# The last stage of an eight-core conv sequence: band products in fp32r, halos of two images together, last samples stored there

## The chip, the cores and the metric

One Trainium2 chip, all eight cores, float32 data. Times are device microseconds of the slowest core; "us" below is always that.

## What is computed

An image batch x (32 images, 16 channels, 64 x 64) goes through four layers. The first is a patch and window attention block. The second (L1) samples each channel at nine displaced places per pixel: `conv(x, W_ref)` gives the displacements, `grid_sample` with bilinear weights gives `samp`, and

```python
out = jnp.einsum('bhwck,ck->bhwc', scr, W_ws) + b_ws      # 9 places k per channel
return out.transpose(0, 3, 1, 2) + x
```

The last two (L2, L3) are the same residual block, two 3 x 3 convolutions of 16 to 16 channels each:

```python
out = jax.nn.relu(conv2d_same(x, w1, b1))
return conv2d_same(out, w2, b2) + x
```

So the end of the program is four convolutions on each image: relu, sum with the block's input, relu, sum.

## The kernel before, in words

`program` runs its stages one after the other, each a block in which the five engines have a program of their own and which ends when all of them have finished. The last three matter here.

**`offset_planes`** computes the displacements of this core's two channels for all 32 images. SP also loads all constants of the later stages there (`Ready.loads`, L1290), among them `conv_band` (128 x 4 x 3 x 128 floats, 768 KB) and `conv_halo` (384 KB), between two loads of x_in.

**`sample_and_weigh`** runs over 32 pairs of images (2 channels x 16 pairs), each of 34 steps. TensorE spreads the coordinates (L1767, L1771), picks lines (L1805) and folds (L1826); ScalarE makes the distances (L1862), POOL the near weights (L1972), VectorE the products (L1873). One centre tile a pair goes through L1857. SP stores the samples of pair q-1 during pair q (`store`, L1676 to L1688): the centre, eight half fields of `value_off`, eight of `value_sym`, a wait for these sixteen, then four small stores for the places that the fields' last rows share. A pair's values exist only after it: VectorE's `copy_values`, `side_values` and `split_values` (L1912, L1919, L1923).

The samples lie in DRAM as one flat array. A *unit* is 8 image rows of one of this core's four images, all channels: 4 x 128 pixels with 16 x 9 samples each, taken as they lie in that array. There are 32 units, 8 an image. Weighing one means: SP loads it (L1698), POOL multiplies by W_ws (L1981, two halves), VectorE sums over the places (L1946, four parts), TensorE transposes (L1791), VectorE adds the bias and the residual into `mixed_image` (L1952). From pair 17 on (`DELAY`) one unit is weighed per pair, in the order of the units: 0 to 14. After the last pair SP stores it (`store(PAIRS - 1)`) and waits for everything, inside this block.

**`finish_images`** does the rest: units 15 to 31 (`weighed_early` is 15) and 16 convolutions. `mixed_image` holds an image as 128 lanes = 8 row phases x 16 channels, with 10 row groups x 66 columns. `phase_lane(r)` puts phase r at lane r % 2 x 64 + r // 2 x 16, so phase 0 is at lane 0 and phase 7 at lane 112. A convolution is then a *band* (the rows that lie in the same group: a 128 x 128 matrix for each of three column taps) and a *halo* (the row above phase 0 and the row below phase 7, a neighbouring group: 128 x 32 matrices, output lanes 0 to 31 and 96 to 127). All of it is float32, into one PSUM bank `acc`, of which there are four. `CONVS` orders them: layers 0 to 3 of images 0 and 1, alternating, then of images 2 and 3. After convolution k TensorE transposes two units (`UNITS_AFTER`, L2136). ScalarE makes relu outputs (L2167), VectorE sums (L2198), unit sums (L2191) and finished units (L2181); POOL multiplies units (L2124), each two ahead of the sums at most (`since(pool, sums_done, n - 1)`). Engines wait in the order in which their program is written. The convolution's matmuls are:

```python
for dx in range(TAPS):                                        # L2149, band
    pe.matmul(a[:], band[:, layer, dx, :], t[:, i, 1:1 + GROUP_ROWS, dx:dx + SIDE], ...)
for dx in range(TAPS):                                        # L2152 and L2154, halo
    pe.matmul(a[0:QUARTER, :], halo[:, layer, 0, dx, :], t[:, i, 0:GROUP_ROWS, dx:dx + SIDE], ...)
    last = pe.matmul(a[FULL - QUARTER:FULL, :], halo[:, layer, 1, dx, :], t[:, i, 2:2 + GROUP_ROWS, dx:dx + SIDE], ...)
```

A float32 matmul of 512 columns shows as two records in the trace.

## Time and profile before

| | us |
|---|---|
| runs of the kernel: median of 3 (lowest, highest) | 2737.48 (2735.57, 2942.56) |
| the profiled execution | 2744.64 |
| its span, from the first to the last instruction of the slowest core (core 7) | 2742.9 |
| spans of the eight cores | 2692.5 to 2742.9 |
| last stage of core 7, from SP's first load to the end of the span | 2643.78 to 2742.9 |

The profile is of one execution on its slowest core. PE is TensorE's matmuls, PEld its weight loads, DVE VectorE, ACT ScalarE, POOL GpSimd, SP SyncE; a "q" behind the name means the DMAs that the engine issues. Busy times overlap between engines, so they don't add up to the span; what sets the end is read from waits and from the timeline. The profiled execution is 7.2 us above the median of the runs.

### The profile page before, as it was taken

The page shows a single profiled execution, that of the slowest core. Times are in us where ns is not written, and L with a number is a line of the kernel's source. Part 1 is how long each engine was busy: PE and PEld are TensorE (multiplying, and loading weights), DVE is VectorE, ACT ScalarE, POOL GpSimd, SP SyncE. Part 2 cuts the span into 40 slices and gives each one's busy share as a digit, 9 for nine tenths or more (in the row PEclk, how much of TensorE's full clock was granted, in tenths as well). Part 3 has the DMA queues.
Part 4 walks back from the last instruction along what each step waited for, and adds up shares of the span by engine and source line. Part 5 has one row for each costly group of instructions (what it writes and reads, how often), then busy time and mean ns, then how long its engine had stood idle before and what let it go on. Part 6 is the DMA issues. An engine that isn't in the chain of part 4 may idle for free. (4 is left out here: it accounts for less than half of the span.)

```text
span 2742.9 us, 53125 instructions; the slowest of 8 cores (2692.5 to 2742.9 us)
## 1 busy us (share of the span) xinstructions
PE 2493.4 (91%) x20484; PEld 1323.2 (48%) x20484; DVE 1637.6 (60%) x2588; ACT 1450.0 (53%) x1782; POOL 905.6 (33%) x1248
## 2 busy tenths in 40 slices
PE   1888889999999969889968499999999999999969
PEld 0333348888888848677832133333333333333322
DVE  7143316666655656555645466666666777777742
ACT  2243432222212223333313599999999999999920
POOL 1111111100001100000033466666666666666631
PEclk9999999999999989999989699999999999999989
DMA  7898870222211468999569221111111111111121
GB/s 214 261 302 275 296 217 13 54 46 43 44 39 39 135 151 236 220 256 258 166 145 300 91 38 26 26 26 27 26 25 31 36 35 35 35 36 36 32 64 42
DMA packets 234994, 300.20 MB, mean 109 GB/s; under 512 B 113732, under 2 KB 183512, under 8 KB 215768
## 3 DMA queue, kind: packets, MB, share of 16 engines
q1 hardware_dynamic: 202968, 251.54, 32.6%
q10 hardware_dynamic: 25600, 23.55, 3.2%
q0 software_dynamic: 6176, 21.72, 3.0%
q8 instruction: 164, 2.69, 0.4%
q14 instruction: 86, 0.70, 0.1%
HBM read 249.05 MB, written 46.68 MB: 108 GB/s over the span
## 5 line engine op out<-in xcount | busy, mean ns | idle before, releaser
L1862 ACT ACTIVATE smp_away<-smp_t 128x1024 int32<-128x1024 f32 (+1 forms) x1056 | 1008.2, 1012 | 64.1 <-PE smp_t L1771 44.8
L1873 DVE SCALAR_TENSOR_TENSOR smp_picked<-smp_away,smp_line 128x512 f32<-128x512 int32 x1024 | 657.7, 683 | 320.6 <-PE smp_line L1805 314.3
L1972 POOL TENSOR_SCALAR smp_near<-smp_away 128x512 f32<-128x512 int32 (+1 forms) x1056 | 672.2, 639 | 392.3 <-ACT smp_away L1862 372.0
L1805 PE MATMUL smp_line<-smp_near,ready_image 64*64 64x512 f32 (+1 forms) x4352 | 546.6, 576 | 1.6 <-DVE smp_picked L1873 0.5
L1767 PE MATMUL smp_t<-ready_coords,ready_spread 64*64 64x512 bf16 x2048 | 406.3, 390 | 39.8 <-PEq L37 38.1
L1771 PE MATMUL smp_t<-ready_coords,ready_spread 64*64 64x512 bf16 x2048 | 402.2, 390 | 0.0
L1826 PE MATMUL smp_value_ps<-smp_picked,ready_fold 128*32 128x256 f32 x4096 | 327.2, 391 | 0.8 <-DVE smp_picked L1873 0.8
L671 PE MATMUL att_proj<-feats_coarse,att_w_coarse 128*128 128x512 f32 x768 | 306.0, 398 | 8.3 <-DMA att_bias_rows<-in_conv_w_b_dram 8.3
L673 PE MATMUL att_proj<-feats_fine,att_w_coarse 128*128 128x512 f32 x768 | 300.2, 391 | 0.0
L672 PE MATMUL att_proj<-feats_coarse,att_w_fine 128*128 128x512 f32 x768 | 299.7, 390 | 0.0
L1767 PEld LDWEIGHTS smp_t<-ready_coords,ready_spread 64*64 64x64 bf16 x2048 | 112.9, 105 | 378.4 <-issue 185.3
L316 PE MATMUL fr_v_ps<-fr_slots,fr_wx 128*128 128x512 f32 x512 | 235.4, 613 | 37.4 <-ACT fr_wx L361 23.2
L1120 ACT ACTIVATE late_rows_coarse<-late_rows 128x2048 fp32r<-128x2048 f32 x60 | 113.6, 1913 | 225.3 <-PE exp_acc L1068 121.3
L896 POOL TENSOR_TENSOR att_w_fine<-w_ring,att_w_coarse 128x1024 fp32r<-128x1024 f32 x24 | 58.5, 2440 | 492.8 <-ACT att_w_coarse L755 492.8
L860 DVE SCALAR_TENSOR_TENSOR att_conv<-att_v_pad,att_tap,att_conv 128x480 f32<-128x480 f32 (+1 forms) x256 | 214.9, 839 | 9.0
L1826 PEld LDWEIGHTS smp_value_ps<-smp_picked,ready_fold 128*32 128x32 f32 x4096 | 80.6, 108 | 288.7 <-issue 249.7
L1153 DVE TENSOR_TENSOR late_rows_fine<-late_rows,late_rows_coarse 128x2048 fp32r<-128x2048 f32 x60 | 136.3, 2291 | 122.3 <-ACT late_rows_coarse L1120 122.3
L316 PEld LDWEIGHTS fr_v_ps<-fr_slots,fr_wx 128*128 128x128 f32 x512 | 96.7, 195 | 166.1 <-issue 116.0
L671 PEld LDWEIGHTS att_proj<-feats_coarse,att_w_coarse 128*128 128x128 f32 x768 | 144.9, 189 | 37.1 <-DMA att_bias_rows<-in_conv_w_b_dram 9.1
L673 PEld LDWEIGHTS att_proj<-feats_fine,att_w_coarse 128*128 128x128 f32 x768 | 144.6, 188 | 31.3
L672 PEld LDWEIGHTS att_proj<-feats_coarse,att_w_fine 128*128 128x128 f32 x768 | 145.0, 189 | 28.4
L1805 PEld LDWEIGHTS smp_line<-smp_near,ready_image 64*64 64x64 f32 x4352 | 144.0, 131 | 29.0 <-DVE smp_picked L1873 20.8
(214 smaller groups left out, 2793.4 us busy)
## 6 DMA issues: line engine op xcount, KB each, us to landing
fr_slots<-in_Wv_w_dram SPq DMA_DIRECT2D x64, 1024.0 KB, 7.6
late_rows<-in_Wout_w_dram SPq DMA_DIRECT2D x64, 1024.0 KB, 8.7
planes<-off_out ACTq DMA_DIRECT2D x8, 1536.0 KB
ready_coords<-planes SPq DMA_DIRECT2D x256, 48.0 KB
attended<-exp_lines ACTq DMA_DIRECT2D x32, 264.0 KB, 14.6
off_x_in<-attended SPq DMA_DIRECT2D x16, 528.0 KB
w_ring<-in_pool_pixels_dram SPq DMA_DIRECT2D x16, 512.0 KB, 5.2
fr_x<-in_tokens_dram POOLq DMA_DIRECT2D x16, 512.0 KB, 9.3
```

The source lines that it names most:

```text
L316: last = pe.matmul(v_ps[j][:], wx[g % WX_RING][:, c, :], slots[k % RING][:, at:at + COLS], start=g == 0 and c == 0, stop=g == GROUPS - 1 a ...
L671: pe.matmul(proj[a][:], w_coarse[a][:, c, :], feats_coarse[:, j, c, :], start=c == 0, stop=False)
L672: pe.matmul(proj[a][:], w_fine[a][:, c, :], feats_coarse[:, j, c, :], start=False, stop=False)
L673: last = pe.matmul(proj[a][:], w_coarse[a][:, c, :], feats_fine[:, j, c, :], start=False, stop=c == KC - 1)
L860: link(dve.scalar_tensor_tensor(acc, src, tap[:, t:t + 1], acc, ALU.mult, ALU.add))
L1767: pe.matmul(t[half * SIDE:(half + 1) * SIDE, 0, :], spread[0:XROW, 0, half * SIDE:(half + 1) * SIDE], pixels[0:XROW, at * n:(at + 1) * n], ...
L1771: last = pe.matmul(t[half * SIDE:(half + 1) * SIDE, 1, :], spread[XROW:FULL, 0, i * SIDE:(i + 1) * SIDE], pixels[XROW:FULL, k * n:(k + 1) ...
L1805: last = pe.matmul(line[half * SIDE:(half + 1) * SIDE, 0:n], image[slot][i * SIDE:(i + 1) * SIDE, :], rhs, start=True, stop=True)
L1826: last = pe.matmul(value_ps[r * QUARTER:(r + 1) * QUARTER, at], fold[:, row, :], picked[(2 * g + i) % (2 * GROUP)][:, e * HALF:(e + 1) * H ...
L1862: act.activation(away[step % AWAY_RING][:, :, 0:n], t_ps[s][:, :, 0:n], ACT.Abs, scale=ONE).then_inc(away_done, 1)
L1873: dve.scalar_tensor_tensor(to, by, ONE, line, ALU.subtract, ALU.mult).then_inc(picked_done, 1)
L1972: pool.tensor_scalar(near[w % X_RING][:, 0:n], away[step % AWAY_RING][:, 0, 0:n], -1.0 / ONE, 1.0, ALU.mult, ALU.add).then_inc(weight_done, 1)
```

## The change

- The band is made in fp32r: input and taps are each split into a rounded part (`x_coarse`, `taps_coarse`, by ScalarE) and the remainder (`x_fine`, `taps_fine`, by VectorE; taps of layers 1 to 3 by POOL), and three products of them replace the float32 one.
- Images 1 and 3 have their 64-lane halves swapped (`phase_lane(r, swapped)`; the host rolls the output back). The halos stay float32 but take only the 64 lanes that hold the neighbour, so those of an even and an odd image use output lanes 0, 96, 64 and 32. TensorE's program now goes by pairs of images, with the twelve halo matmuls between the even image's band and most of the odd one's.
- The tap constants (128 x 4 x 2 x 3 x 160 floats) are no longer loaded in the offset stage but by SP at the end of sampling; so are the residual lines of the late units.
- Units are weighed in the order in which the pairs complete them (`unit_order`): 22 of them in sampling, from pair 10 on (`FIRST_AT`), and ten (22, 17, 19, 21, 23 of image 2, 24, 26, 28, 30, 31 of image 3) in the last stage; all of images 0 and 1 are there when it begins. Unit 22 can be loaded before the last pair is stored, the other nine only after.
- The last pair's samples are stored in the last stage, half of the fields by SP and half by POOL.

The diff, cut to its core:

```diff
-def weighed_early():
-    per_channel = BATCH // PAIR
-    return OWN_CH * per_channel - (per_channel + 1)
+def last_pair_of(u):
+    each = UNIT * 128 * TERMS // PIX
+    return max(n // (PLACES * BATCH) * (BATCH // PAIR) + n % BATCH // PAIR for n in range(u * each, (u + 1) * each))
+def unit_order():
+    return sorted(range(OWN * (SIDE // 8)), key=last_pair_of)
+def first_unit_at():
+    return last_pair_of(unit_order()[0]) + 2
+def weighed_late():
+    return unit_order()[OWN_CH * (BATCH // PAIR) - first_unit_at():]
...
-            return q - DELAY if q >= DELAY else None
+            return q - FIRST_AT if q >= FIRST_AT else None
...
             pairs(sp, body)
-            store(PAIRS - 1)
-            samples_written(PAIRS)
+            sp.dma_start(ready.conv_taps[:], conv_taps).then_inc(taps_loaded, 16)
+            for n, u in enumerate(weighed_late()):
+                sp.dma_start(last_of.x_in[:, n].rearrange("p r w -> p (r w)"), unit_lines(residual, u)).then_inc(last_of.x_loaded, 16)
+            samples_written(PAIRS - 1)
+            for n, u in enumerate(weighed_late()):
+                if last_pair_of(u) < PAIRS - 1:
+                    sp.dma_start(last_of.taken[:, n], unit_samples(samples, u)).then_inc(last_of.taken_loaded[n], 16)
...
+                at = ORDER[u]
+                swapped = at // UNITS % 2
                 for r in range(TWO):
+                    to = (r + swapped) % TWO * UNIT_P
...
+        UNITS_AFTER = {1: [0], 5: [1, 2], 6: [3, 4], 7: [5, 6]}
+        UNITS_AFTER = [UNITS_AFTER.get(k, []) for k in range(len(CONVS))]
+        BETWEEN = {8: [7, 8, 9]}
...
+            b, c = images(LAST_PAIR)
+            sp.dma_start(samples[c, FIELD, b, :].rearrange("b (h w) -> h b w", w=SIDE), last_of.centre_v[:]).then_inc(rest_stored, 16)
+            for r in range(GROUP):
+                for s in range(2):
+                    sp.dma_start(half_fields(samples, b, c, r, 0)[s], lanes(last_of.value_off, r, s)).then_inc(off_stored, 16)
+            sp.wait_ge(off_stored, LAST_PAIR * OFF + OFF // 2)
+            sp.wait_ge(sym_stored, OFF // 2)
+            for m in range(FIELD):
+                sp.dma_start(samples[c, m, b, 0:SIDE],
+                             last_of.value[m * QUARTER + USED:m * QUARTER + USED + PAIR, 0:SIDE]).then_inc(rest_stored, 16)
+            sp.wait_ge(rest_stored, (LAST_PAIR + 1) * REST)
+            for n, u in enumerate(LATE):
+                if last_pair_of(u) == LAST_PAIR:
+                    sp.dma_start(taken[:, n], unit_samples(samples, u)).then_inc(taken_loaded[n], 16)
...
+            b, c = images(LAST_PAIR)
+            for r in range(GROUP):
+                for s in range(2):
+                    pool.dma_start(half_fields(samples, b, c, r, FIELD + 1)[s], lanes(last_of.value_sym, r, s)).then_inc(sym_stored, 16)
+            for n in range(len(LATE)):
+                if 1 + n < LAYERS:
+                    pool.wait_ge(taps_coarse_done, n + 2)
+                    pool.tensor_tensor(taps_fine[:, n + 1], taps[:, n + 1, :, :, 0:FULL], taps_coarse[:, n + 1].bitcast(F32), ALU.subtract
+                                       ).then_inc(taps_split_late, 1)
+                pool.wait_ge(taken_loaded[n], 16)
...
+            KINDS = ((taps_coarse, x_coarse), (taps_fine, x_coarse), (taps_coarse, x_fine))
+            def begin(k, layer, i):
+                pe.wait_ge(coarse_done, SPLIT.index((layer, i)) + 1)
                 if layer:
-                    wait_finished(pe, layer - 1, i)
+                    wait_whole(pe, layer - 1, i)
+                    pe.wait_ge(pads_zero, 4)
+                    since(pe, taps_split_late, layer)
                 else:
-                    since(pe, unit_done, (i + 1) * UNITS - FIRST)
-                if k >= RING:
-                    wait_finished(pe, *CONVS[k - RING])
-                a, t = acc[k % RING], source[layer]
+                    pe.wait_ge(taps_split, 1)
+                if k >= RING and CONVS[k - RING][0] == LAYERS - 1:
+                    pe.wait_ge(y_done, FINAL.index(CONVS[k - RING][1]) + 1)
+            def whole(layer, i):
+                pe.wait_ge(fine_done, SPLIT.index((layer, i)) + 1)
+            def band(k, layer, i, kind, dx, start, stop):
+                w, t = KINDS[kind]
+                return pe.matmul(acc[k % RING][:], w[:, layer, i % 2, dx, 0:FULL], t[:, i, 1:1 + GROUP_ROWS, dx:dx + SIDE],
+                                 start=start, stop=stop, skip_group_check=True)
+            def edges(k, layer, i, dx, stop):
+                for row, shift in ((0, 0), (ROW_PHASES - 1, 2)):
+                    near = phase_lane(ROW_PHASES - 1 - row, i % 2) // SIDE * SIDE
+                    to = phase_lane(row, i % 2) // QUARTER * QUARTER
+                    last = pe.matmul(acc[k % RING][to:to + QUARTER, :], taps[near:near + SIDE, layer, i % 2, dx, FULL:],
+                                     source[layer][near:near + SIDE, i, shift:shift + GROUP_ROWS, dx:dx + SIDE],
+                                     start=False, stop=stop, skip_group_check=True)
+                return last
+            for k in range(0, len(CONVS), 2):
+                (layer, i), (_, j) = CONVS[k:k + 2]
+                begin(k, layer, i)
+                for kind in range(2):
+                    for dx in range(TAPS):
+                        band(k, layer, i, kind, dx, kind == 0 and dx == 0, False)
+                whole(layer, i)
                 for dx in range(TAPS):
-                    pe.matmul(a[:], band[:, layer, dx, :], t[:, i, 1:1 + GROUP_ROWS, dx:dx + SIDE],
-                              start=dx == 0, stop=False, skip_group_check=True)
+                    band(k, layer, i, 2, dx, False, False)
+                for n in BETWEEN.get(k, []):
+                    turn(n)
+                begin(k + 1, layer, j)
+                band(k + 1, layer, j, 0, 0, True, False)
                 for dx in range(TAPS):
-                    pe.matmul(a[0:QUARTER, :], halo[:, layer, 0, dx, :], t[:, i, 0:GROUP_ROWS, dx:dx + SIDE],
-                              start=False, stop=dx == TAPS - 1, skip_group_check=True)
-                    last = pe.matmul(a[FULL - QUARTER:FULL, :], halo[:, layer, 1, dx, :],
-                                     t[:, i, 2:2 + GROUP_ROWS, dx:dx + SIDE],
-                                     start=False, stop=dx == TAPS - 1, skip_group_check=True)
+                    last = edges(k, layer, i, dx, dx == TAPS - 1)
+                    edges(k + 1, layer, j, dx, False)
                 last.then_inc(conv_done, 1)
-                for u in UNITS_AFTER[k]:
-                    turn(u)
+                for n in UNITS_AFTER[k]:
+                    turn(n)
+                for kind in range(3):
+                    if kind == 2:
+                        whole(layer, j)
+                    for dx in range(TAPS):
+                        if kind or dx:
+                            last = band(k + 1, layer, j, kind, dx, False, kind == 2 and dx == TAPS - 1)
+                last.then_inc(conv_done, 1)
+                for n in UNITS_AFTER[k + 1]:
+                    turn(n)
...
+                act.activation(taps_coarse[:, layer], taps[:, layer, :, :, 0:FULL], ACT.Copy).then_inc(taps_coarse_done, 1)
+            def coarse_image(i):
+                since(act, unit_done, units_of(i))
+                act.activation(x_coarse[:, i], x[:, i], ACT.Copy).then_inc(coarse_done, 1)
+            act.wait_ge(taps_loaded, 16)
+            coarse_image(0)
+            coarse_taps(0)
+            coarse_image(1)
+            for layer in range(1, LAYERS):
+                coarse_taps(layer)
+            for k, (layer, i) in enumerate(CONVS):
+                if layer == LAYERS - 1:
+                    if i < early:
+                        coarse_image(early + i)
+                    continue
+                if layer % 2 == 0:
+                    act.wait_ge(conv_done, k + 1)
+                    act.activation(rows(inner, i), image(acc[k % RING]), ACT.Relu, bias=bias[:, layer:layer + 1]
+                                   ).then_inc(inner_done, 1)
+                wait_whole(act, layer, i)
+                act.activation(rows(x_coarse, i), rows(block_out if layer % 2 else inner, i), ACT.Copy).then_inc(coarse_done, 1)
...
+            fine_image(0)
+            dve.wait_ge(taps_coarse_done, 1)
+            dve.tensor_tensor(taps_fine[:, 0], taps[:, 0, :, :, 0:FULL], taps_coarse[:, 0].bitcast(F32), ALU.subtract).then_inc(taps_split, 1)
+            fine_image(1)
...
+                    whole_output(k)
+                for n in UNITS_AFTER[k]:
+                    finish_unit(n)
+                if layer < LAYERS - 1:
+                    fine_output(k)
+                elif i < early:
+                    if i == 0:
+                        for n in UNITS_AFTER[k + 1]:
+                            sum_unit(n)
+                    else:
+                        fine_image(early)
+                        for n in BETWEEN[k + 1]:
+                            sum_unit(n)
+                        for n in BETWEEN[k + 1]:
+                            finish_unit(n)
+                        fine_image(early + 1)
+                    continue
+                for n in UNITS_AFTER[k + 1] if k + 1 < len(CONVS) else []:
+                    sum_unit(n)
```

New constants: for each layer `conv_taps` holds both lane orders, and behind the 128 band columns 32 halo columns, in which the lanes of one half feed the upper edge and those of the other half the lower. `coarse_image` copies all 10 x 66 columns of an image, `fine_image` subtracts over the same; `fine_output` and the copy beside it take the 8 x 64 inner ones.

## Rows read from the trace of the kernel before

**Rows 1.** The page: TensorE's busy time, share of the span, instructions.
```profile
PE 2493.4 (91%) x20484; PEld 1323.2 (48%) x20484; DVE 1637.6 (60%) x2588; ACT 1450.0 (53%) x1782; POOL 905.6 (33%) x1248
```

**Rows 2.** Timeline, 2614 to 2652: start us, us, engine, line, operation, [idle before].
```profile
2614.90 5.68 SPq L1671 DMA_DIRECT2D ready_side<-signs  x8
...
2627.59 0.69 DVE L1923 SCALAR_TENSOR_TENSOR smp_value_off<-smp_value,smp_value_sym 128x512 f32<-128x512 f32 x1
...
2628.98 5.11 SPq L1684 DMA_DIRECT2D samples<-smp_value_off  x8
...
2643.78 0.40 SPq L2108 DMA_DIRECT2D fin_taken<-samples  x1
...
2645.25 5.49 PE L2149 MATMUL fin_acc<-ready_mixed_image,ready_conv_band 128*128 128x512 f32 x6 [19.18 <-DVE fin_block_out L2174]
...
2648.85 4.21 POOL L2124 TENSOR_TENSOR fin_terms<-fin_taken,ready_w_all 128x576 f32<-128x576 f32 x3 [28.43 <-DMA fin_taken<-samples]
```

**Rows 3.** Windows, middle of the hole: busy us of each engine, PEclk, DMA share, GB/s.
```profile
2632.00:2636.00 4.00, 0.00 (x0) 0.00 (x0) 0.00 (x0) 0.00 (x0) 0.00 (x0) 0.50 0.10 25
```

**Rows 4.** Chain of waits in the last stage: start us, us, what.
```profile
2645.25 5.49 PE fin_acc L2149 x6
...
2706.23 2.77 PE fin_acc L2149 x6
...
2710.41 0.42 PE fin_acc L2152
2710.84 0.42 PE fin_acc L2152
...
2711.70 2.77 PE fin_acc L2149 x6
...
2739.12 0.75 DVE fin_y L2198
```

**Rows 5.** Timeline of the expand stage, 1199 to 1203.
```profile
1199.66 0.39 PE L1082 MATMUL exp_own<-late_w_coarse,late_x_coarse 128*128 128x512 f32 x1
...
1202.61 0.39 PE L1083 MATMUL exp_own<-late_w_coarse,late_x_fine 128*128 128x512 f32 x1
```

**Rows 6.** Timeline of sampling, the fold's matmuls.
```profile
2580.84 0.64 PE L1826 MATMUL smp_value_ps<-smp_picked,ready_fold 128*32 128x256 f32 x8
```

**Rows 7.** Groups by line, whole span: count | busy us, mean ns | idle before.
```profile
L1153 DVE TENSOR_TENSOR late_rows_fine<-late_rows,late_rows_coarse 128x2048 fp32r<-128x2048 f32 x60 | 136.3, 2291 | 122.3 <-ACT late_rows_coarse L1120 122.3
...
L896 POOL TENSOR_TENSOR att_w_fine<-w_ring,att_w_coarse 128x1024 fp32r<-128x1024 f32 x24 | 58.5, 2440 | 492.8 <-ACT att_w_coarse L755 492.8
...
L354 ACT ACTIVATE feats_coarse<-fr_full 128x512 fp32r<-128x512 f32 x32 | 20.1, 629 | 1.0
```

**Rows 8.** The page's DMA issues: count, KB each, us to landing.
```profile
fr_slots<-in_Wv_w_dram SPq DMA_DIRECT2D x64, 1024.0 KB, 7.6
...
w_ring<-in_pool_pixels_dram SPq DMA_DIRECT2D x16, 512.0 KB, 5.2
```

**Rows 9.** Groups by line and shape, 2640 to 2743.
```profile
L2124 POOL TENSOR_TENSOR fin_terms<-fin_taken,ready_w_all 128x576 f32<-128x576 f32 x17 | 24.1, 1429 | 44.9 <-DMA fin_taken<-samples 42.7 <-DVE fin_sums L2191 2.1
...
L2191 DVE TENSOR_REDUCE fin_sums<-fin_terms 128x64 f32<-128x576 f32 x17 | 12.1, 749 | 6.9 <-POOL fin_terms L2124 6.7
...
L2181 DVE SCALAR_TENSOR_TENSOR ready_mixed_image<-fin_turned,ready_b_col,fin_x_in 64x64 f32<-64x64 f32 x34 | 9.4, 277 | 14.0 <-PE fin_turned L2136 13.5
...
L2167 ACT ACTIVATE fin_inner<-fin_acc,ready_conv_bias 128x512 f32<-128x512 f32 x8 | 5.5, 690 | 103.6 <-PE fin_acc L2154 103.6
```

**Rows 10.** Centre tiles of sampling: pairs 1 to 16, then 18 to 31.
```profile
L1857 ACT ACTIVATE smp_centre_u<-smp_t x16: 271/271/272, 1608.1 to 2108.9; 64x128 f32<-64x128 f32 x16
...
L1857 ACT ACTIVATE smp_centre_u<-smp_t x14: 271/271/271, 2176.1 to 2614.7; 64x128 f32<-64x128 f32 x14
```

**Rows 11.** The offset stage: timeline of TensorE, windows.
```profile
1452.55 53.41 PE L1320 MATMUL off_raw<-off_x_in,off_band 128*32 128x512 f32 x480 [7.13 <-DMA off_x_in<-attended]
...
1400.00:1540.00 140.00, 87.28 (x768) 24.34 (x768) 73.56 (x67) 35.74 (x56) 57.98 (x30) 0.82 0.85 246
```

More of the change, by code:

```diff
@@ L1450, in images, with __init__, sb, half_fields @@
     return slice(q % in_channel * PAIR, (q % in_channel + 1) * PAIR), q // in_channel
-def weighed_early():
-    per_channel = BATCH // PAIR
-    return OWN_CH * per_channel - (per_channel + 1)
+def last_pair_of(u):
[7 more added lines that the diff above has]
+    return unit_order()[OWN_CH * (BATCH // PAIR) - first_unit_at():]
+class Last:
+    def __init__(self, nc, ctx):
+        def sb(n, shape):
+            return ctx.enter_context(nc.sbuf_tensor(f"last_{n}", shape, F32))
+        sem = semaphores(nc, ctx, "last")
+        FULL, late = nc.NUM_PARTITIONS, len(weighed_late())
+        self.centre_v = sb("centre_v", [SIDE, PAIR, SIDE])
+        self.value, self.value_off, self.value_sym = (sb(n, [FULL, COLS]) for n in ("value", "value_off", "value_sym"))
+        self.taken = sb("taken", [FULL, late, UNIT, TERMS])
+        self.x_in = sb("x_in", [UNIT * CH, late, 2, PAD])
+        self.off_stored, self.rest_stored, self.x_loaded = sem("off_stored"), sem("rest_stored"), sem("x_loaded")
+        self.taken_loaded = [sem(f"taken_loaded{n}") for n in range(late)]
+REST = 16 * (1 + FIELD)
+OFF = 16 * 4 * GROUP
+def half_fields(samples, b, c, r, first):
+    return samples[c, first:first + FIELD, b.start + r // 2, :].rearrange(
+        "m (k h s e x) -> s e m k h x", h=2, s=2, e=2, x=COLS // 2)[:, r % 2]
+def lanes(t, r, s):
+    at = r * QUARTER + 8 * s
+    return t[at:at + 8, :].rearrange("p (h x) -> p h x", h=2)
+def unit_samples(samples, u):
+    flat = samples.rearrange("c k b x -> (c k b x)").rearrange("(u t p k) -> u p t k", t=UNIT, p=128, k=TERMS)
+    return flat[u]
+def unit_lines(residual, u):
+    units = SIDE // 8
+    return residual[u // units * CH:(u // units + 1) * CH, u % units * 8:(u % units + 1) * 8, :].rearrange(
+        "c (t r) w -> t c (r w)", r=2)
 class Ready:
@@ L1578, in sample_and_weigh @@
         UNITS = SIDE // UNIT_ROWS
-        DELAY = IN_C + 1
-        assert UNITS * OWN == PAIRS
+        ORDER, FIRST_AT = unit_order(), first_unit_at()
+        assert all(last_pair_of(ORDER[n]) <= FIRST_AT + n - 2 for n in range(PAIRS - FIRST_AT))
         UNIT_P = UNIT * CH
@@ L2161, in _, with coarse_taps @@
         @block.scalar
         def _(act):
[L2163 to L2168 removed]
+            def coarse_taps(layer):
+                act.activation(taps_coarse[:, layer], taps[:, layer, :, :, 0:FULL], ACT.Copy).then_inc(taps_coarse_done, 1)
@@ L2170, in _, with finish_unit @@
         @block.vector
         def _(dve):
+            def finish_unit(n):
+                i, row = LATE[n] // UNITS, 1 + LATE[n] % UNITS
+                dve.wait_ge(turned_done, n + 1)
+                dve.wait_ge(x_loaded, len(LATE) * 16)
+                for r in range(TWO):
+                    to = (r + i % 2) % TWO * UNIT_P
+                    last = dve.scalar_tensor_tensor(x[to:to + UNIT_P, i, row, 1:1 + SIDE],
+                                                    turned[n % SUM_RING][:, r, :], ready.b_col[:, 0:1], x_in[:, n, r, 1:1 + SIDE],
+                                                    ALU.add, ALU.add)
+                last.then_inc(unit_done, 1)
```

199 lines of the change are left out of this document (82 added, 117 removed).

## The prediction

> **What bounds the kernel now.** I went from the page to the last 130 us. The page has TensorE busy for 91% of the span [rows 1]. That average hides what matters here: sampling keeps TensorE full, and then there is a hole of 19.2 us before the first convolution [rows 2]. In it the last pair's samples are split at 2628.3, stored by SP's queue alone, sixteen half fields at 0.64 us each, until 2639.2; their landing, four small stores and the landing of these take 4.6 more, and only then does the last stage begin, at 2643.8. Four microseconds from the hole's middle have a granted clock of 0.50, the 1.2 GHz level [rows 3]. The chain of waits inside the last stage is TensorE and nothing else: sixteen convolutions, 5.47 us from one start to the next when no transposes stand between [rows 4]. Its terms: a float32 pass of 512 columns takes 0.43 us (the two matching halo passes of the two edges run side by side), so band and halo are six such rounds each, 2 x 2.57 = 5.13, and 0.34 is left for going from 128*128 to 128*32 tiles and back. The first convolution runs at the low clock: its band takes 5.49 against 2.77, 2.7 us lost [rows 4]. From 2645.25 to 2739.12 it is 93.9 us: 16 x 5.47 = 87.5, 2.7 for the clock, 3.7 for 17 transposes and short waits. ScalarE and VectorE have room: 0.69 us per inner output [rows 9], 0.75 per sum.
>
> **The last stage's matmuls.** Per pair of images the band becomes 2 x 3 kinds x 3 taps = 18 fp32r matmuls. The expand stage has such matmuls with a fresh weight tile each: 13 steps from 1199.66 to 1202.61, 0.227 us [rows 5]. 18 x 0.227 = 4.09. The halo becomes twelve float32 matmuls of 64*32 tiles, on four different column groups. No row shows that shape. From below: four 128*32 tiles run abreast in sampling, eight passes of 256 columns in 0.64 us where one after the other at half of 0.43 would be 1.7 [rows 6]; so 3 x 2 x 0.43 = 2.57 for both images. From above: only two at a time, as in the halo of today, 5.13. I take 2.57, since column groups are what separates the tiles in both rows. With one switch there and back, 0.34, a pair is 7.0 us against 10.94; over eight pairs 56.0 against 87.5: -31.5.
>
> Does the split hide? In the pair's order image k is done 2.04 (nine bands) + 0.23 + 0.17 + 2.57 = 5.0 us in. Its output (0.69 by ScalarE or 0.75 by VectorE), then ScalarE's rounded copy of 512 columns (0.63 [rows 7]) and three handovers of about 0.1 make 6.7: just ahead of the next pair at 7.0. The remainder on VectorE (2291 ns for 2048 columns, so 0.57 for 512) is needed 1.4 us later than the copy. Image k+1 is done at 7.0, its copy at 8.7, wanted at 9.0. So nothing of it shows, but with 0.3 us to spare; if that cover goes, each 0.1 costs 0.8 in all, and I allow 0 to 6.
>
> **The seam.** Sampling now ends when VectorE has split the last pair (2628.3) and SP has run dry. SP is free of its side loads at 2620.6 [rows 2]; it then issues the taps, ten residual loads at 0.5 and one unit, done by about 2627, so VectorE decides and the last stage opens near 2628.5 instead of 2643.8. The first convolution needs the taps, 128 x 15,360 bytes = 1920 KB, issued by 2621.2. 512 KB land in 5.2 and 1024 KB in 7.6 [rows 8], 4.7 ns a KB: 11.8 us, 2633.0. This gates ScalarE, which waits for the taps before its first copy: image 0 (660 columns, 629 ns x 660/512 = 0.81), taps of layer 0 (768 columns, 0.94), VectorE's remainder of the taps (0.86 [rows 7]), 0.2 to hand over: TensorE starts at 2635.8. From below 2631.5 (taps in time), from above 2638 (taps at half the rate of the rows). 2645.25 - 2635.8: -9.5, between -14 and -7. The idle time is still 10 us, so the first convolution pays the same 2.7 for the clock: 0.
>
> **The ten late units.** The stores of the last pair now lie beside early convolutions: SP issues 8 of 0.64, POOL 8 (its price isn't in the rows; 0.64 as SP's from below, twice that from above, and 1.0 taken), so until 2634 to 2639, and the 4.6 us as now: 2638 to 2643.5. Then the first product of a unit comes 5.1 later, as from 2643.78 to 2648.85 [rows 2]; nine units at 1.43 on POOL [rows 9]. The last product could be made by 2661 at the worst, early enough for what follows. What is late is the order written for the engines. VectorE sums unit 1 only after conv 4's remainder, and POOL's product n waits for sum n-2. With TensorE at 2635.8 + 2.7 + two pairs + 5.0, conv 4 is done at 2657.5, its remainder at 2659.7, sums 1 and 2 (0.75 each [rows 9]) at 2661.2. TensorE ends that pair at 2659.4 and stands before transpose 2: 1.9. After the fourth pair it waits for sum 6 behind whole output 6, finishes 3 and 4 and two sums: 1.5. In the fifth pair the remainder of image 2 comes after finishes 5 and 6: 1.2. The worst is the chain to image 3: three sums (2.25, product 9 also waiting for sum 7, 1.4), three finishes (6 x 0.28 = 1.7), ScalarE's copy 0.81 and handovers, 5.0 us in which TensorE has nothing. Together 9.6; from below 4 (chains overlap more), from above 15. Ten transposes instead of 17 and what they waited for: 3.7 becomes 1.2, -2.5. The stage after its start: -31.5 + 9.6 - 2.5 = -24.4. POOL's three tap remainders (2440 ns for 1024 columns, so 1.83 each [rows 7]) fit ahead of layers 1, 2 and 3.
>
> **Sampling.** Pairs 10 to 16 now weigh a unit each. Pairs without one last (2108.9 - 1608.1)/15 = 33.39, with one (2614.7 - 2176.1)/13 = 33.74 [rows 10]: 7 x 0.35 = +2.5. The swapped lanes only change a start partition: 0.
>
> **The stage before sampling.** Band and halo loads, 768 + 384 KB, go from the offset stage. There TensorE waited 7.1 us for x_in, which is issued just behind them, and the transfer engines moved 246 GB/s over the stage [rows 11]: 1.18 MB are up to 4.8 us. ScalarE's later waits for its own stores may take part of it back: -3, between -5 and 0. The 1.97 MB of taps at the other end fall where the queues were nearly empty.
>
> **Sum.** -9.5 - 24.4 + 2.5 - 3.0 = -34.4. The profiled execution took 2744.64 (span 2742.9); it becomes 2710.2. The runs' median, 2737.48, lies 7.2 below that execution, so I forecast 2703.
>
> **Rivals.** (A) *The four halo tiles do not run abreast.* Image k's two tiles read opposite row halves and write the same PSUM bank. For: in every sampling line the two row halves go to two different banks (line_ps differs by image), so no row shows this. The issue order would then give two rounds a tap for each of the two passes, 5.13 as now: 8 x 2.57 = +20.5, 2723.5. Against: they write different partitions of the bank. The Trainium skill, TensorEngine Tiling (Array Packing), Gotcha 1: PSUM Pressure, says "Different row tiles cannot access same PSUM bank simultaneously"; by that rule this rival holds, and no trace of before can show it. (B) *A tight fit*: my waits are overstated, taps in time (-4.3), late units only 4 (-5.6), sampling and loads at their best (-3): 2690. (C) *The split does show*: 6 us, units at 15 (+5.4), taps late (+2.3): 2717. (D) *Slower than before*: the waits between fp32r groups keep TensorE at 1.2 GHz through the last stage. Each pair then costs up to 6.7 us more, eight of them 53 less the 2.7 counted: +50.6, 2753.6. It decides from 34.4/6.7, five of eight pairs at the low level. For: the hole brings the clock to 0.50 [rows 3]. Against: after it, one convolution of work brought it back, and all waits I foresee but one are under 2 us. (E) *No shorter*: the seam saves nothing because taps and code loading collide and the late units cost the rest: 2737. I see no row for it.
>
> **Chances.** Forecast 0.58, A 0.14, B 0.12, C 0.11, D 0.03, E 0.02. The range reaches from below B to above A, 2684 to 2728; the forecast's own is 2694 to 2713. Faster by over 2%, about what a measurement of this kernel can tell from no change, would need 2682.7: only B with a stage shorter by 7 us more, 0.07. Slower by over 2% needs 2792, which even D doesn't reach: 0.01. Within 2%: 0.92.
>
> **What would show it.** TensorE's first matmul of the last stage 7 to 8 us after sampling's last split, behind the taps' landing; bands 0.23 us apart; four halo tiles starting together, six rounds of 0.43 a pair (5.1 would be A); ScalarE's copies ending just before the band that reads them; TensorE idle 1 to 2 us after the third and fourth pair and about 5 before image 3; granted clock 1.0 from some 5 us in; pairs 10 to 16 at 33.74. The forecast is wrong if the stage from its first matmul to the last VectorE output isn't 67 to 72 us (93.9 before), or if the hole isn't 7 to 12 us.

## The result, and the profile after

Comparable executions of the changed kernel stand to those of the kernel before as 0.988, 95% interval 0.985 to 0.991: 2704.6 us on the scale of the median before, 2695.6 to 2713.7 by the interval. It is faster, but by less than 2%. A later batch on one chip, five rounds, gave 0.9865 (0.984 to 0.989). The profiled execution took 2713.27 us against 2744.64.

The page of the changed kernel: span, busy time of TensorE.

```profile
span 2711.5 us, 53322 instructions; the slowest of 8 cores (2654.8 to 2711.5 us)
...
PE 2494.7 (92%) x20532; PEld 1339.5 (49%) x20532; DVE 1650.1 (61%) x2626; ACT 1467.4 (54%) x1802; POOL 916.1 (34%) x1266
```

TensorE's busy time is that of before [rows 1] in a span that is 31 us shorter. That says nothing of the change: the page takes the slowest core, another one each time, and this one was busy for 516 of its first 600 us at a granted clock of 0.93, the other for 493 at 0.97. The end of the run has to be read. The seam first, in the timeline (start us, us, engine, line, operation, in brackets the idle time before; SPq is SP's queue of DMA issues):

```profile
2621.50 0.57 SPq L1777 DMA_DIRECT2D ready_conv_taps<-in_conv_taps_dram  x1
...
2622.11 7.88 SPq L1779 DMA_DIRECT2D last_x_in<-residual  x10
...
2628.79 0.69 DVE L1973 SCALAR_TENSOR_TENSOR last_value_off<-last_value,last_value_sym 128x512 f32<-128x512 f32 x1
2630.03 0.48 SPq L1783 DMA_DIRECT2D last_taken<-samples  x1
...
2631.74 0.76 ACT L2283 ACTIVATE fin_x_coarse<-ready_mixed_image 128x660 fp32r<-128x660 f32 x1 [10.82 <-PEq L37]
...
2632.41 5.12 SPq L2173 DMA_DIRECT2D samples<-last_value_off  x8
2632.53 0.85 DVE L2324 TENSOR_TENSOR fin_x_fine<-ready_mixed_image,fin_x_coarse 128x660 fp32r<-128x660 f32 x1 [3.05 <-ACT fin_x_coarse L2283]
...
2633.30 0.95 DVE L2345 TENSOR_TENSOR fin_taps_fine<-ready_conv_taps,fin_taps_coarse 128x768 fp32r<-128x768 f32 x1
...
2634.39 1.62 PE L2234 MATMUL fin_acc<-fin_x_coarse,fin_taps_coarse 128*128 128x512 f32 x3 [7.12 <-DVE fin_taps_fine L2345]
```

These answer to [rows 2]. The split ends at 2629.48 and the first matmul starts at 2634.39: 4.9 us instead of 17.0. The stores (line 2173) now lie beside the convolutions. In between VectorE isn't what is waited for: SP is, with ten residual loads behind the taps that take 0.79 us each on the mean (0.51 to 1.56) and one unit load, until 2630.5. The stage opens 1.2 us later, and then ScalarE and VectorE work in a chain of 0.76, 0.85 and 0.95 us. The list of DMA issues (KB each, us to landing) says that the taps weren't waited for:

```profile
ready_conv_taps<-in_conv_taps_dram SPq DMA_DIRECT2D x1, 1920.0 KB, 8.4
```

Issued by 2622.1, they had landed by 2630.5, before the stage opened at 2631.7. The last stage in the chain of waits (start us, us, what), the rows that answer to [rows 4]:

```profile
2634.39 4.39 PE fin_acc L2234 x10
2638.79 2.72 PE fin_acc L2241 x22
...
2678.99 4.59 PE fin_acc L2241 x24
2683.58 4.47 PE fin_acc L2234 x18
2688.05 2.71 PE fin_acc L2241 x24
2690.76 4.48 PE fin_acc L2234 x18
...
2707.25 0.75 DVE fin_y L2333
```

A pair of images is 4.47 of band and 2.71 of halo, 7.18 us, where two convolutions took 10.94. The 24 halo passes take 2.71 us, so they are six rounds of 0.43 (a round is the time of one pass, in which several tiles can work side by side) and a switch: four tiles abreast. The first ten fp32r matmuls take 4.39 us at the low clock, against 0.237 for one at the high level, 2.0 us more. At 2678.99 a halo takes 4.59 once more; that was not foreseen. TensorE's timeline ahead of it:

```profile
2644.41 0.30 PE L2212 MATMUL fin_turned<-ready_ident,fin_sums 128*64 128x128 f32 x1 [0.81 <-DVE fin_sums L2320]
...
2660.05 0.30 PE L2212 MATMUL fin_turned<-ready_ident,fin_sums 128*64 128x128 f32 x1 [0.80 <-DVE fin_sums L2320]
2660.71 0.30 PE L2212 MATMUL fin_turned<-ready_ident,fin_sums 128*64 128x128 f32 x1 [0.36 <-DVE fin_sums L2320]
...
2668.97 0.30 PE L2212 MATMUL fin_turned<-ready_ident,fin_sums 128*64 128x128 f32 x1 [0.47 <-DVE fin_sums L2320]
...
2672.61 0.97 PE L2234 MATMUL fin_acc<-fin_x_fine,fin_taps_coarse 128*128 128x512 f32 x3 [1.20 <-DVE fin_x_fine L2324]
...
2675.61 0.30 PE L2212 MATMUL fin_turned<-ready_ident,fin_sums 128*64 128x128 f32 x1 [1.37 <-DVE fin_sums L2320]
2678.20 0.80 PE L2234 MATMUL fin_acc<-fin_x_coarse,fin_taps_coarse 128*128 128x512 f32 x1 [2.29 <-ACT fin_x_coarse L2283]
2678.92 4.66 PE L2241 MATMUL fin_acc<-ready_mixed_image,ready_conv_taps 64*32 64x512 f32 x24
```

The brackets are TensorE's waits for the late units: 0.81 after the first pair, 1.2 after the third, 0.8 after the fourth (0.36 of it before 2669.63), 1.2 for image 2's remainder, then 1.37 and 2.29 on the way to image 3, with only transposes between. In all they are 7.9 us, the same on each of the eight cores. The windows (busy us of PE, PEld, DVE, ACT, POOL, then the granted clock, DMA share, GB/s):

```profile
2632.00:2636.00 4.00, 1.61 (x4) 1.35 (x5) 3.37 (x6) 4.00 (x6) 3.67 (x7) 0.50 0.44 112
...
2637.10:2638.40 1.30, 1.30 (x5) 0.98 (x3) 0.00 (x0) 0.00 (x0) 1.30 (x2) 0.50 0.26 56
2638.40:2638.70 0.30, 0.30 (x2) 0.00 (x0) 0.00 (x0) 0.00 (x0) 0.30 (x1) 1.00 0.05 14
...
2675.00:2676.00 1.00, 0.30 (x1) 0.11 (x1) 0.95 (x3) 0.00 (x0) 0.00 (x0) 0.97 0.00 0
2676.00:2677.00 1.00, 0.00 (x0) 0.00 (x0) 0.92 (x4) 0.00 (x0) 0.00 (x0) 0.50 0.02 8
```

The clock is at 0.50 at the start (the 1.2 GHz level), as in [rows 3], comes back to 2.4 GHz at 2638.4, as the first band ends, and drops again at 2676.0, in the longest of the waits; most of the halo behind it runs at half speed.

One core says little where the cores of one execution differ by 57 us in their spans. So I took two lengths on each of the eight cores from the groups of instructions by tile: the *gap*, from the end of the last split to the first matmul of the last stage, and the *stage*, from there to the start of the last output.

```
                      gap, us        stage, us
before                16.7 to 17.0   92.9 to 93.9
after                  3.9 to 5.0    72.7 to 73.6
after, again           4.2 to 5.4    72.0 to 74.1
stores in sampling    18.4 to 19.5   72.2 to 74.5
loads earlier          3.8           72.5 to 73.9
taps in offset stage   3.7 to 3.8    72.6 to 73.8
no late units          3.9 to 5.0    59.7 to 60.7
units rescheduled      3.8 to 5.1    62.3 to 62.9
halo image by image    4.2 to 4.9    77.0 to 77.9  (six cores)
float32 band           1.4 to 2.2    72.4 to 76.8
both edits             3.7 to 3.8    62.2 to 62.8
both, again            3.7 to 3.8    62.2 to 62.8
both, float32 band     1.1 to 1.2    67.4 to 68.8
```

### The profile page after: what moved, and what is told of

Same layout as the page of the kernel before. It is cut to its first block and busy times, and to the rows that moved or that the text cites. A ratio compares the mean times of both kernels' runs of the same rounds, so it can differ in the third digit from the quotient of the medians.

```text
span 2711.5 us, 53322 instructions; the slowest of 8 cores (2654.8 to 2711.5 us)
## 1 busy us (share of the span) xinstructions
PE 2494.7 (92%) x20532; PEld 1339.5 (49%) x20532; DVE 1650.1 (61%) x2626; ACT 1467.4 (54%) x1802; POOL 916.1 (34%) x1266
## 5 line engine op out<-in xcount | busy, mean ns | idle before, releaser
L316 PE MATMUL fr_v_ps<-fr_slots,fr_wx 128*128 128x512 f32 x512 | 258.0, 664 | 14.1 <-DMA fr_slots<-in_Wv_w_dram 10.6
L316 PEld LDWEIGHTS fr_v_ps<-fr_slots,fr_wx 128*128 128x128 f32 x512 | 105.4, 211 | 155.2 <-issue 129.0
L673 PEld LDWEIGHTS att_proj<-feats_fine,att_w_coarse 128*128 128x128 f32 x768 | 144.6, 188 | 31.4
```

Source lines behind the costliest of these rows:

```text
L316: last = pe.matmul(v_ps[j][:], wx[g % WX_RING][:, c, :], slots[k % RING][:, at:at + COLS], start=g == 0 and c == 0, stop=g == GROUPS - 1 a ...
L673: last = pe.matmul(proj[a][:], w_coarse[a][:, c, :], feats_fine[:, j, c, :], start=False, stop=c == KC - 1)
```

## The experiments

Each starts from the changed kernel. Where only one execution was taken its time isn't compared, as stages far from the edit differ by more than the edit is worth; gap and stage are.

**The seam alone.** The last pair's stores go back into the sampling block; everything else stays.

```diff
             for n, u in enumerate(weighed_late()): ...
+            store(PAIRS - 1)
+            samples_written(PAIRS)
 # last stage: SP's and POOL's stores of the last pair
-            sp.dma_start(samples[...], lanes(last_of.value_off, r, s)) ...
-            pool.dma_start(half_fields(samples, ...), lanes(last_of.value_sym, r, s)) ...
```

> The changed kernel with the last pair stored and awaited by SP inside sampling again; only the nine unit loads stay in the last stage. The gap from VectorE's last split to the first band matmul is 16.97 us before and 4.91 us after the change. Theory (the seam): the stores are what held the block open, so the gap goes back to 17 to 21 us (SP now has 7.9 us of residual loads ahead of the stores) and the stage from the first matmul to the last output stays at 72 to 74. Rival (the gap is the taps and the splitting): it stays under 10 us.

The timeline of that kernel:

```profile
2628.26 0.69 DVE L1975 SCALAR_TENSOR_TENSOR last_value_off<-last_value,last_value_sym 128x512 f32<-128x512 f32 x1
...
2630.48 5.09 SPq L1734 DMA_DIRECT2D samples<-last_value_off  x8
2635.62 5.03 SPq L1734 DMA_DIRECT2D samples<-last_value_sym  x8
...
2645.52 0.75 ACT L2271 ACTIVATE fin_x_coarse<-ready_mixed_image 128x660 fp32r<-128x660 f32 x1 [25.13 <-PEq L37]
```

SP issues sixteen half fields in a row again, and the stage opens 16.6 us after the split instead of 2.2. The gap grows by 14.5 on the mean of the cores, to 19.0; the stage stays within its spread (72.8 on the mean, 73.1 in the changed kernel). So the moved stores are worth 14.5 us, 2.2 more than the gap shows against the kernel before (12.3): that much the loads and splits at the seam cost, which the kernel before hasn't got.

**The two halo rows of the images one after the other.**

```diff
                 for dx in range(TAPS):
                     last = edges(k, layer, i, dx, dx == TAPS - 1)
+                for dx in range(TAPS):
                     edges(k + 1, layer, j, dx, False)
```

> The changed kernel with the twelve halo matmuls of a pair issued image by image, so that two tiles at most can run together instead of four. Theory (four abreast is what makes the halo cheap): the halo of a pair takes 5.1 to 5.3 us instead of 2.7 and a pair 9.7 instead of 7.18, the stage 8 x 2.5 = 20 us longer, about 92 less what the unit waits give back (3 to 5 us, since the sums then come in time): 87 to 91. Rival (two tiles are as fast, the gain is the narrower tiles): 72 to 76.

Neither came out. The stage grew by 4.4 us on six cores. Cores 6 and 7 took 87 to 88 and are left out: their granted clock was 0.80 and 0.82 already at the end of sampling and 0.71 to 0.81 in the last stage. TensorE's timeline:

```profile
2654.57 3.66 PE L2241 MATMUL fin_acc<-fin_inner,ready_conv_taps 64*32 64x512 f32 x24
...
2662.62 3.66 PE L2241 MATMUL fin_acc<-fin_block_out,ready_conv_taps 64*32 64x512 f32 x24
...
2670.66 3.66 PE L2241 MATMUL fin_acc<-fin_inner,ready_conv_taps 64*32 64x512 f32 x24
```

A halo is 3.66 us instead of 2.78: 0.88, two rounds more, and not six. Windows of a round each show why (the first count is the matmul records that touch the window, so those of two neighbouring rounds):

```profile
2655.00:2655.44 0.44, 0.44 (x4) 0.11 (x2) 0.00 (x0) 0.00 (x0) 0.00 (x0) 1.00 0.00 0
...
2655.87:2656.30 0.43, 0.43 (x8) 0.15 (x4) 0.00 (x0) 0.00 (x0) 0.00 (x0) 1.00 0.00 0
...
2657.60:2658.00 0.40, 0.40 (x4) 0.00 (x0) 0.40 (x1) 0.00 (x0) 0.00 (x0) 1.00 0.00 0
```

Two tiles at a time at the start and at the end, four in the middle. By these counts and those of the windows between, 2, 2, 4, 4, 4, 4, 2 and 2 passes run a round; the second image's first passes start at 0.90 us, while the first image, issued ahead of it, has its third of six passes. So TensorE starts matmuls on free tiles while earlier ones still wait for theirs, but not all of them; one image after the other would have given twelve rounds, 5.1. Eight pairs at 0.88 are 7.0, and the stage shows 4.4: the other 2.6 probably fell into time in which TensorE would have waited for units anyway, which this run alone doesn't show. The order in which the change issues them, the images alternating, is worth 4.4 us; what it is worth that tiles run abreast at all, no order of issue here showed.

**No late units.** The ten units of the last stage are left out: their products, sums, transposes and finishes, and the loads of the nine that need the last pair. Images 2 and 3 lack those rows, so the output isn't the right one.

```diff
-        UNITS_AFTER = {1: [0], 5: [1, 2], 6: [3, 4], 7: [5, 6]}
+        UNITS_AFTER = {}
...
-        BETWEEN = {8: [7, 8, 9]}
+        BETWEEN = {8: []}
...
```

> The changed kernel without the weighing of the ten late units in the last stage (no unit loads, products, sums, transposes or additions there; images 2 and 3 lack those rows); the stores of the last pair and all convolutions stay. Theory (TensorE stands behind unit sums for 10.3 us, plus 1.9 us at the low clock that these waits bring, plus 1.2 us of transposes): the stage falls from 72.9 to 58.5 to 61, eight pairs of 7.18 and 2 us of low clock. Rival (the waits are those of the split, or of fp32r weights): it stays over 66.

Stage 60.1 us on the mean, 13.0 less. Eight pairs of 7.19 and 2.0 for the clock at the start are 59.5, so without units TensorE waits only once, for 0.16 us, and the clock does not drop again. The splits of the outputs do hide.

**The units in another order.** Nothing is left out. POOL may run four products ahead, sums are taken after convolutions 1, 3 and 5, when VectorE is free, and finishes are moved so that no output stands behind a unit that isn't ready.

```diff
-terms = [sb(f"terms{s}", ...) for s in range(2)]
+terms = [sb(f"terms{s}", ...) for s in range(4)]
-                since(pool, sums_done, n - 1)
+                since(pool, sums_done, n - 3)
-        UNITS_AFTER = {1: [0], 5: [1, 2], 6: [3, 4], 7: [5, 6]}
-        BETWEEN = {8: [7, 8, 9]}
+        UNITS_AFTER = {2: [0, 1], 5: [2, 3, 4, 5], 7: [6, 7, 8, 9]}
+        SUMS_AFTER = {1: [0, 1], 3: [2, 3, 4, 5], 5: [6, 7, 8, 9]}
+        FINISH_BEFORE, FINISH_AFTER = {5: [2, 3]}, {3: [0, 1], 5: [4, 5]}
...
```

> The changed kernel with the late units' sums moved into the stretches in which VectorE idles (two after convolution 1, four after 3, four after 5), transposes after 2, 5 and 7, and four buffers for the products instead of two. Nothing is left out. Theory (the waits are made by the order written for VectorE and POOL, not by the data): TensorE's idle time between its first and last band falls from 10 us to 1 to 3 us and the stage from 72.9 to 62 to 65. Rival (the samples of the last pair come too late for any earlier order): it stays over 69.

Stage 62.5 us, 10.6 less. Its timeline of TensorE at the transposes:

```profile
2678.29 0.60 PE L2212 MATMUL fin_turned<-ready_ident,fin_sums 128*64 128x128 f32 x4
...
2685.90 0.60 PE L2212 MATMUL fin_turned<-ready_ident,fin_sums 128*64 128x128 f32 x4
...
2689.42 0.51 PE L2234 MATMUL fin_acc<-fin_x_coarse,fin_taps_coarse 128*128 128x512 f32 x1 [0.78 <-ACT fin_x_coarse L2281]
2689.86 2.35 PE L2241 MATMUL fin_acc<-ready_mixed_image,ready_conv_taps 64*32 64x512 f32 x20
```

Four transposes in a row with no wait ahead of them, a wait of 0.78 us for image 3's copy (1.0 in the whole stage, with one of 0.22), and the halo after it at full speed. So the waits came from the written order and the two buffers of terms together, not from the data, and the clock's second drop went with them. What order and buffers are worth each wasn't tried. The ratio, 0.980, has an interval of 0.948 to 1.012 and decides nothing; the eight stages do.

**The loads earlier.** Taps and residual rows are loaded in pair 4 of sampling, two pairs after the one in which the residual rows are laid (`LAY_AT` is 2), instead of at sampling's end.

```diff
+                if q == LAY_AT + 2:
+                    sp.wait_ge(residual_laid, PHASES * 16)
+                    sp.dma_start(ready.conv_taps[:], conv_taps) ...
+                    for n, u in enumerate(weighed_late()): sp.dma_start(last_of.x_in[:, n] ...) ...
-            sp.dma_start(ready.conv_taps[:], conv_taps) ...
-            for n, u in enumerate(weighed_late()): sp.dma_start(last_of.x_in[:, n] ...) ...
```

> The changed kernel with the tap load and the ten residual loads of the late units issued by SP in pair 4 of sampling instead of after pair 31. Theory (SP's 7.9 us of residual loads behind the 1.97 MB of taps, not VectorE, end the sampling block 2.2 us after VectorE's last split): the gap from the last split to the first matmul falls from 4.91 to 3.6 to 4.0 us, the ratio to before goes from 0.988 to 0.987. Rival (the block's end is set elsewhere, for instance by the last unit load): 4.9 stays. Second rival (2 MB beside the pair's loads delay a pair of sampling): pairs 4 and 5 together are over 67.5 us instead of 66.9.

Gap 3.8 us on all eight cores, where it was 3.9 to 5.0 (4.5 on the mean): 0.7 us, and the spread is gone. SP's slow issues were what ended the block. The ratio, 0.982 (0.949 to 1.015), decides nothing. The second rival holds on some cores: from the centre tile of pair 4 to that of pair 5 it takes 33.9 to 34.2 us on four of the eight, where it takes 33.4 on the other four and on every core of the changed kernel. In the three later kernels with the early loads it is 33.4 to 34.8, and 37.3 on one core. On the mean of the cores that is 0.1 to 0.6 us, so the early loads pay back a part of the 0.7.

**The taps in the offset stage.** The load goes back to where band and halo were loaded in the kernel before; it is 1.97 MB now, where these were 1.18.

```diff
-                ... (self.conv_bias[:], ins["conv_bias"])]
+                ... (self.conv_bias[:], ins["conv_bias"]), (self.conv_taps[:], ins["conv_taps"])]
...
-            sp.dma_start(ready.conv_taps[:], conv_taps).then_inc(taps_loaded, 16)
```

> The changed kernel with the 1.97 MB of taps loaded in the offset stage, where 1.18 MB of band and halo were loaded before the change. Theory of the prediction (that stage moves at the rate of its transfers, 246 GB/s): the time from the offset stage's first x_in load to sampling's first matmul grows by up to 8 us, and the whole by 5 to 8 less 1.5 for the shorter seam: ratio 0.989 to 0.991. Rival (ScalarE's waits for its own stores take it back): no growth, ratio 0.987.

The gap is 3.8 here as well; SP issues the ten residual loads in 5.5 us instead of 7.9, now that no taps are on their way. From the first matmul of the offset stage to the first centre tile of sampling it takes 167.2 us on the mean of the cores (162.5 to 174.9), against 164.1 (159.3 to 167.8) in the changed kernel and 164.3 (163.1 to 165.0) before. That is 3.1 us more, between the 8 of the theory and the nothing of the rival, with a spread from core to core that is wider; the ratio, 0.986 (0.967 to 1.004), decides neither. TensorE's waits for x_in on core 5 (us in total, times, longest), changed kernel and this one (L1374 is VectorE's clearing of x_in):

```profile
PE off_raw L1320 <- DVE off_x_in L1374: 19.0, 1, 19.0
PE off_raw L1320 <- DMA off_x_in<-attended: 9.5, 2, 5.0
```

```profile
PE off_raw L1320 <- DMA off_x_in<-attended: 28.9, 4, 18.6
```

This core shows no difference, 28.5 against 28.9. On cores 3 and 7 the same waits grow from 21.5 and 23.2 us to 36.4 and 39.3. On the mean of the cores the matmul phase lasts 95.7 us before, 91.1 after (91.1 also in the later batch), 98.5 here; what lies between it and sampling 68.6, 73.0, 68.6. So taking the loads out did shorten the phase by 4.6, and 4.4 of it were given back behind it. By what wasn't tried.

**The band in float32.** Three products per image as before; no splits by ScalarE, VectorE and POOL.

```diff
-                w, t = KINDS[kind]
+                w, t = taps, source[layer]
-                for kind in range(3): ... for dx in range(TAPS): band(...)
+                for dx in range(TAPS): band(...)
...
# and coarse_image, coarse_taps, fine_image, fine_output and the taps' remainders are left out
```

> The changed kernel with the band in float32 (three matmuls an image from the unsplit image and taps; no rounded copies and no remainders anywhere); halos of two images together, seam and units as changed. Theory: a pair is 6 x 0.853 + 2.57 + 0.34 = 8.0 us instead of 7.18, and the start needs no split: first matmul 2.6 us sooner, the stage 6 to 7 us longer in pairs less 2 to 4 us of unit waits, 75 to 78. Rival (the splitting costs the engines as much as fp32r saves): 73 or less.

The chain of waits of that kernel, two pairs:

```profile
2673.82 5.35 PE fin_acc L2226 x12
2679.17 2.71 PE fin_acc L2233 x24
2681.88 5.35 PE fin_acc L2226 x12
2687.23 2.71 PE fin_acc L2233 x24
```

A pair is 8.06 us, 0.88 more, and eight of them 7.0. Yet gap and stage together are 76.9 on the mean of the cores, 0.8 less than the changed kernel's 77.7. Five cores have the stage where the theory had it, two (72.4 and 72.6) where the rival had it, one (74.1) lies between. Of the 7.0 the stage shows 1.8, as TensorE would otherwise have waited for units, and the gap gives 2.6 back (1.9 instead of 4.5), as nothing is split at the start. In the changed kernel the fp32r products gain nothing by these two lengths.

**Both edits, and float32 in them.** The loads earlier and the units rescheduled.

> The early loads and the new unit schedule together, nothing left out. If the two waits are independent the gains add: gap 3.8, stage 62 to 65, 9 to 12 us less than the changed kernel, ratio to before about 0.984. If the earlier start only brings TensorE sooner to data that isn't there, the gain of the start is lost again in the stage.

Gap 3.8 and stage 62.5: the two gains add, 11.4 us below the changed kernel. Median 2690.39 us (2687.72 to 2728.30, four executions); the ratio, 0.975 (0.944 to 1.005), is too wide to use. In more rounds, beside the changed kernel on one chip:

> The kernel with both edits again, in more rounds, beside the changed kernel on one chip, for the size of its gain. Theory: gap 3.8 us and stage 62.5 us on every core, in all 11 to 12 us below the changed kernel, so a ratio to the kernel before about 0.983 (the changed kernel's 0.988 less 11.5 / 2740). Rival (the earlier loads and the denser units cost something outside the last stage, which the per-core numbers leave out): a difference to the changed kernel under 8 us.

> The changed kernel as it is, for the comparison on one chip: ratio 0.985 to 0.991 to the kernel before, gap 4 to 5 us, stage 72.7 to 73.6 us.

0.983 (0.981 to 0.986) and 0.987 (0.984 to 0.989): 8.8 us between them by the whole time, with intervals that just overlap; gap and stage give 11.4 again (66.3 against 77.7). The rival began below 8 us, so the whole time doesn't decide between the two. In the profiled executions something is lost elsewhere: from the first centre tile to the last, sampling took 1044.3 us on the mean of the cores against 1043.2, and 0.6 of the 1.1 lie in pair 4, which has the early loads. Then with the band in float32:

> The loads moved and the units rescheduled as in the kernel with both, but the band in three float32 products per image instead of nine fp32r steps, with no split. Theory (the fp32r products were worth nothing before only because their 0.9 us a pair went into waits for units and into the splits at the start): with the waits gone they are worth what the pairs say. A pair takes 8.07 us instead of 7.19 (chain of the float32 run against the changed kernel), so stage 62.5 + 8 x 0.88 = 69.5 us, gap 1.4 to 2.2 us instead of 3.8, sum 71 to 72 against 66.3. Rival (the splits on ScalarE and VectorE themselves hold the stage up, and a float32 band loses nothing): sum 65 to 68.

```profile
2648.47 5.37 PE fin_acc L2228 x8
...
2689.80 5.35 PE fin_acc L2228 x12
2695.15 2.71 PE fin_acc L2235 x24
...
2715.93 0.75 DVE fin_y L2293
```

Gap and stage are 69.0 on the mean: 2.8 more than with fp32r, where the theory had at least 4.8 (71 to 72), the rival little (65 to 68). Here the chain is TensorE from the first matmul to the last; with fp32r it still waits, as at 2689.42 above, for 1.0 to 1.4 us on each core. That is most of the 1.6 us by which the stage is shorter than expected (67.9, not 69.5); the gap is 1.2 instead of 1.4 or more, and the rest stays open. So by gap and stage fp32r is worth 2.8 us once the units are out of the way, and nothing before. The whole time doesn't show it: 0.983 (0.981 to 0.985) here, 0.983 (0.981 to 0.986) with fp32r, on the same chip.

## Why the prediction was right or wrong

The total came out: 2703 forecast, 2704.6 measured; in the profiled execution -34.4 forecast, -31.4 measured. That is partly luck, as steps missed on both sides: the seam gained 2.6 us more than forecast, the stage 3.4 less, the offset stage 2.8 less. The terms as measured add up to -30.5.

- *The seam* (-9.5 forecast, -12.1 measured; inside its bounds). Both of its steps failed. "VectorE decides and the last stage opens near 2628.5", so 0.2 us after the split: it opened 2.2 after it, as SP's ten issues took 0.79 us each and not 0.5, and the change of block took 1.2. "This gates ScalarE": the taps landed in 8.4 us, not 11.8, as the slope between the two sizes of [rows 8] does not go on to 1920 KB; they had landed before anyone asked. First matmul 4.9 us after the split, not 7.5. TensorE's idle time there, the hole, was forecast at 10 us and is 7.1 on this core and 6.2 to 7.2 on the eight: at the lower edge of "7 to 12 us" on two cores, below it on six.
- *The pair* (7.0 forecast, 7.18 measured, so 1.5 over eight). The step that missed was the band's: in [rows 5] a step of fp32r is 0.227, here 0.237 (0.71 for three), so eighteen are 4.27 and not 4.09. What is left for halo and switch, 2.91, is as forecast.
- *The units' waits and transposes* (9.6 + 1.2 forecast, 11.5 measured, taken as the stage less pairs and clock). The places were right, but for the first late unit, whose sum stands behind a remainder (0.81 us); the waits after the third and fourth pair were 1.2 and 0.8 instead of 1.9 and 1.5. Leaving the units out gives their size, and another order gives most of it back, so they come from the order as written.
- *The clock* (2.7 forecast, 2.0 at the start). "Granted clock 1.0 from some 5 us in" failed: the low level came again during the waits on the way to image 3, +1.9. Rival D, in which waits keep the clock low, named the mechanism; it decided for one halo, not for five pairs. Together the stage: 57.5 + 2.0 + 1.9 + 11.5 = 72.9, against 69.5 forecast and outside the 67 to 72 that I had called the limit. By that sign the account of the stage was wrong, although the total lay in its range.
- *Sampling* (+2.5): 2.5 on most cores, 2.8 on core 5.
- *The offset stage* (-3): -0.2 on the mean of the cores. The matmul phase gave 4.6, of which I had expected that "part" is taken back; nearly all was.
- *The split hides*: shown by the stage without units, to within 0.6 us over eight pairs. What follows the last output is 0.4 longer, unexplained.
- *Rival A* is refuted: 24 passes in 2.71 us. It was the only rival for which a stated rule spoke.

## What to carry to other kernels

When a stage is made faster, list what shared its time: here 7 us of faster matmuls bought nothing in the last stage until the side work's order was rewritten, and that rewriting alone was worth 10.6 us there, a third of the 32.7 that the change brought in gap and stage. Price a load at a seam by what its queue issues behind it as well as by its landing. Look for waits that are charged twice: here those of 1.20, 1.37 and 2.29 us close to each other cost their own time and 1.9 us more, as a slower clock for the halo behind them.

## What the runs showed of the hardware

- Four 64*32 tiles, two and two on opposite row halves, ran abreast while writing different partitions of one PSUM bank: 24 passes of 512 columns in 2.71 us, where [rows 4] have 0.42 for a round of two 128*32 tiles. The Trainium skill, TensorEngine Tiling (Array Packing), Gotcha 1: PSUM Pressure, says that "Different row tiles cannot access same PSUM bank simultaneously". This trace contradicts it, for tiles that write different partitions.
- TensorE started passes on free tiles ahead of earlier issued ones on busy tiles: with the halo issued image by image, the second image's began 0.90 us in, while the first image needs six rounds of 0.43, so until 2.6. The halo took 3.66 us and not the 5.1 of twelve rounds.
- Ten loads of 33 KB took SP's queue 7.9 us to issue (0.51 to 1.56 each) while a load of 1920 KB issued ahead of them was on its way, and 5.5 us (0.50 to 0.54 each) in the run that loads the taps elsewhere.
- The next block of the program opened 1.1 to 1.2 us after the last of the engines had finished the one before, on all cores of the changed kernel and of the two with the taps loaded elsewhere.
